# Long attention on eight cores: 32-column value tiles, another beginning and tail, and exponentials that carry their own wait

## The chip, the cores and the metric

The kernel runs as one program on the 8 cores of a Trainium2 chip (two dies of four cores). The metric is the device time of the slowest core, in microseconds (us). Engines are named as in the profile: PE is TensorE's matmuls, PEld its weight loads, DVE is VectorE, ACT is ScalarE, POOL is GpSimd, SP is SyncE, which issues DMAs.

## The reference, cut to what matters

`x` is (2, 8192, 1024). All weights are float32.

```
xn = layernorm(x)                        # no scale, no bias
h  = layernorm(xn) * ln_scale + ln_bias
q, k, v = 16 heads of 64 from (h @ w_down_q.T) @ w_up_q.T, and so on (latent width 512)
q, k = rope(q), rope(k)
s  = softmax(q k^T / 8) v  @ w_out.T + xn          # every query sees all 8192 keys
g  = silu(xn @ base_w.T + base_b + 2 * lora(xn, softmax gate over 8 experts))
return x + s * g
```

## The kernel before, in words

Each core owns 2048 query rows of one batch element and all 8192 key rows of it. One list, ORDER (L330), written out by the generators `_phase1` (L173) and `_steps` (L235), holds every step of the program; each engine's program walks that list and emits its own part of each step, so the order within an engine's queue is the order of the list. PSUM has eight banks: in the first phase two for transposes (t0, t1), four for the down projections (c0 to c3), two for builds (b0, b1). In the second phase banks 0 and 1 hold the scores of even key blocks, 2 and 3 those of odd ones, bank 4 the value sums, bank 5 the denominators, and 6 and 7 are b0 and b1.

**First phase.** 64 tiles of 128 rows of x are loaded by SP into a ring of 12 (`xload`, L1107). DVE takes statistics (`bn`, L773, two instructions a tile, and `agg`, L783), ACT turns them into 1/std (`rsq`, L1024) and writes the normalized tile (`xh`, L1043), PE transposes it (`xt`, L559), DVE copies the transposed tile to SBUF (L811). Each chunk of 512 rows (four tiles, index `i` with quarters `j`) then goes through the down projections `ckv` and, for the core's own first four chunks, `cq` (L568), whose PSUM ACT evacuates. Both down weights are staged as float32 (`wload`, L1114) and scaled by the layernorm scale (`wscale`): `w_dkv` by DVE (L803), `w_dq` by ACT (L1035). `beta` (L544) computes weight times bias, in float32, with 64 one-column matmul records a weight. Beside chunk `i` PE also builds keys and values of the first head pair for chunk `i - 3` (`kp`, `v`, `rot`, and `qp`, `qrot` for queries). The rotary table of a chunk is loaded by SP (`trig`, L1121), which first waits until DVE has used the one three chunks back.

**Second phase.** There are 8 groups `g` (head pairs), 4 query chunks `c` of 512, and 64 key blocks `k` of 128: 2048 steps `i`. A step yields the exponential of block `i` (`exp`, L1076: one ACTIVATE of 128x1024 for the two heads), then the score matmuls of block `i + 2` (`qk`, L631: two 64-row matmuls side by side), then at every even `k` other than 2 and 4 two parts of work pulled from a list (L278), then at odd `k` the sums of a pair of blocks (`av`, L649). A pair's `av` is four 64-column value matmuls into bank 4 (L665), two side by side at a time, and four 32-column matmuls with a tile of ones into bank 5 (L674), all four side by side. `exp` stands behind two wait instructions: the scores are full (L1079), and the sums of six blocks earlier are done (L1081), so that the ring `probs` of six buffers can be written. The pulled parts build keys, values and queries of the next group and compute the feed-forward branch (`lm`, `gmt`, `u`), whose gate and rest (`g`, `e`) go to HBM as `ge_h`. At the end of each query chunk DVE copies banks 4 and 5 (`evac`, L873), PE spreads the denominators (`bc`, L679, float32), DVE copies them, takes four reciprocals (`rcp`, L886) and multiplies (`aomul`, L891); POOL stores the result to `attn_h`.

In the last group there is nothing left to build. Instead the out projection runs three matmuls at a slot (`po`, L728: for each 128 rows `tt` and half `h`, eight matmuls over the eight groups), chunk `c - 1` beside chunk `c`. Chunk 3 is projected after the loop. `atin` (L1167) brings seven groups' attention of a chunk back into `at_buf`, the eighth comes from `aomul`. `gein` (L1181) brings a row tile of gate and rest; DVE multiplies and adds (L1005, L1009), POOL stores 512 KB tiles to `out` (L1278).

Of the kernel before, what the change touches and what calls it, by code (L numbers as in the profile page):

```python
# [172 lines left out]
def _phase1():  # L173
# [20 lines left out]
    yield ("beta", 1)  # L194
    yield ("wscale", 1)
    for i in range(1, 19):
        job = _build_job(0, i - 3) if i >= 3 else []
        for j in range(4):
# [15 lines left out]
            if i == 1 and j == 1:  # L214
                yield ("wscale", 0)
                yield ("beta", 0)
            if i < 15 and j >= 2:
                yield ("bn", 4 * i + 2 * j)
                yield ("bn", 4 * i + 2 * j + 1)
            if i < 15 and j == 3:  # L220
                yield ("agg", i + 1)
            if 2 <= i < 18:
                for kind in ("ckv", "cq") if i < 6 else ("ckv",):
                    _use((kind, i - 2, j), f"c{ckv_slots % 4}")
                    ckv_slots += 1
                    yield (kind, i - 2, j)
# [8 lines left out]
def _steps():  # L235
# [12 lines left out]
    for i in range(NT):  # L248
# [51 lines left out]
        for st in later.pop(i, ()):  # L300
            if st[0] == "po_ready":
# [8 lines left out]
    for p in range(4):  # L310
        yield ("rcp", e, p)
    yield ("aomul", e)
    for part in _po_parts(NCH - 1):
        yield from part


def _po_parts(n):
    out = []
    for j in range(4):
# [3 lines left out]
        if tt + 2 < 16:  # L323
            out[-1].append(("gein", tt + 2))
    if n + 2 < NCH:
        out[-1].append(("atin", n + 2))
# [11 lines left out]
def build_nc():  # L338
# [44 lines left out]
    ones = T("ones", [128, 32], BF16)  # L383
    probs = T("probs", [128, R * 1024], BF16)
# [72 lines left out]
    def ge_in(tt):  # L457
        return k0[:, :].bitcast(F32)[:, 2048 * (tt % 2):
                                     2048 * (tt % 2 + 1)]

    def at_buf(n):
        return v0[:, 4096 * (n % 2):4096 * (n % 2 + 1)]
# [4 lines left out]
    def v_res(g):  # L467
        return v1 if g % 2 else v0[:, :]

# [10 lines left out]
    def bank_bf(b):  # L480
        return psb[:, 1024 * b:1024 * (b + 1)]

    names = (["ph0", "ph1", "wb0", "wb1", "a_ws", "v_bn", "v_agg", "v_nm", "v_ws", "v_c",
# [5 lines left out]
             [f"xld{i}" for i in range(XR)] +  # L489
# [43 lines left out]
    def tensor_program(pe):  # L533
# [8 lines left out]
        for st in ORDER:  # L542
            kind = st[0]
            if kind == "beta":  # L544
# [4 lines left out]
                pe.wait_ge(SEM[f"wb{w}"], 16)  # L549
                for m in range(4):  # L550
                    for k in range(8):
                        i = pe.matmul(  # L552
                            psum(st)[:, m:m + 1],
                            wstage(w)[:, 512 * k + 128 * m:
                                      512 * k + 128 * (m + 1)],
# [767 lines left out]
```

## Time and profile before

| what | value |
|---|---|
| median of 3 runs | 2474.11 us (2472.78 to 2696.71) |
| the profiled execution, its own time | 2473.74 us |
| its span, slowest core (5) | 2472.2 us; the eight cores 2462.9 to 2472.2 |
| mean granted TensorE clock | 0.989 to 0.992 |
| PE, ACT, DVE, POOL busy | 94%, 86%, 41%, 4% |
| exponentials | 2048, first starts at 293.9 us, last at 2426.5 us |

The span runs from the first to the last instruction of a core; 1.5 us of the execution's time lie outside it. Busy shares are of the span. Matmuls are pipelined: a record of 0.39 us overlaps the next one, so what a matmul costs is read from the distance between starts.

### The profile page before, as it was taken

Reading aid. Unit: us, or ns where it says so; the run is one execution under the profiler, and the core shown is the slowest. Engines: PE = TensorE matmul, PEld = TensorE weight load, DVE = VectorE, ACT = ScalarE, POOL = GpSimd, SP = SyncE. Lnnn points to the kernel's source line nnn. Section 1 sums busy time; section 2 is a strip of 40 time slices with the busy share of each in tenths; the row PEclk is TensorE's granted clock in tenths of the full one; section 3 lists DMA queues with packets and bytes.
Section 4 is the critical chain, followed back from the end, with each engine's and each line's share of the span. In section 5 each row is a group of like instructions: output and inputs, shape, how many; then the busy total and the mean of one; then the engine's idle time right before and its main releaser. Section 6 shows DMA issues by size and latency. Waiting matters only on the chain.

```text
span 2472.2 us, 48919 instructions; the slowest of 8 cores (2462.9 to 2472.2 us)
## 1 busy us (share of the span) xinstructions
PE 2324.7 (94%) x17168; PEld 794.9 (32%) x17168; DVE 1005.1 (41%) x1680; ACT 2134.5 (86%) x2299; POOL 98.1 (4%) x164
## 2 busy tenths in 40 slices
PE   5988799999999999999999999999999999989996
PEld 5444333323333323232333233332333233322222
DVE  3578424434344434433343435343434444312223
ACT  2556499999999999898999999999999999999992
POOL 0000100000000000000000000000000000000000
PEclk9999899999999999999999999999999999999997
DMA  8567551222221312222231212221222122232333
GB/s 248 162 190 230 133 110 59 80 67 57 62 71 54 95 46 84 71 54 67 67 97 61 58 50 84 73 64 41 80 63 71 54 67 78 41 93 88 108 95 116
DMA packets 131370, 215.80 MB, mean 87 GB/s; under 512 B 23008, under 2 KB 88032, under 8 KB 129088
## 3 DMA queue, kind: packets, MB, share of 16 engines
q1 hardware_dynamic: 101856, 163.12, 22.1%
q0 software_dynamic: 29280, 49.56, 7.3%
q8 instruction: 147, 2.41, 0.4%
q14 instruction: 87, 0.71, 0.1%
HBM read 178.73 MB, written 41.42 MB: 89 GB/s over the span
## 4 chain that ended last, share of the span: by engine, by line
PE 64%; ACT 20%; issue 7%; DVE 5%; DMA 2%; ACTq 1%; SPq 0%; DVEq 0%; POOL 0%; POOLq 0%
ACT probs L1082 20%; PE ps L643 18%; PE ps L665 16%; PE ps L674 9%; PE ps L624 5%; PE ps L598 4%; PE ps L578 4%; PE ps L739 2%; DVE st_bn L780 2%; PE ps L683 1%; PE ps L715 1%; PE ps L552 1%; PE ps L616 1%; DMA k<-w_dkv_t 1%; PE ps L564 1%
## 5 line engine op out<-in xcount | busy, mean ns | idle before, releaser
L1082 ACT ACTIVATE probs<-ps 128x1024 bf16<-128x1024 f32 x2048 | 1977.0, 1025 | 144.9 <-PE ps L645 68.7
L643 PE MATMUL ps<-qt_d,arena 64*128 64x512 bf16 x1024 | 394.3, 385 | 33.7 <-ACT probs L1082 32.7
L643 PE MATMUL ps<-qt_d,k 64*128 64x512 bf16 x1024 | 395.3, 386 | 18.2 <-ACT probs L1082 16.9
L674 PE MATMUL ps<-probs,ones 128*32 128x512 bf16 x4096 | 410.0, 390 | 0.0
L645 PE MATMUL ps<-qt_d,k 64*128 64x512 bf16 x1024 | 396.5, 388 | 0.0
L645 PE MATMUL ps<-qt_d,arena 64*128 64x512 bf16 x1024 | 396.3, 387 | 0.0
L665 PE MATMUL ps<-probs,arena 128*64 128x512 bf16 x2048 | 319.1, 391 | 0.6 <-ACT probs L1082 0.6
L665 PE MATMUL ps<-probs,v 128*64 128x512 bf16 x2048 | 319.5, 392 | 0.0
L830 DVE TENSOR_TENSOR ab_buf<-ps,trig_r 128x512 bf16<-128x512 f32 x160 | 110.3, 690 | 392.1 <-PE ps L598 292.6
L674 PEld LDWEIGHTS ps<-probs,ones 128*32 128x32 bf16 x4096 | 105.1, 93 | 422.9 <-issue 422.9
L643 PEld LDWEIGHTS ps<-qt_d,arena 64*128 64x128 bf16 x1024 | 94.7, 92 | 308.8 <-issue 298.2
L643 PEld LDWEIGHTS ps<-qt_d,k 64*128 64x128 bf16 x1024 | 94.7, 93 | 285.5 <-issue 271.0
L624 PE MATMUL ps<-wu_d,ckv_in 128*128 128x128 bf16 x2048 | 158.8, 221 | 16.1 <-DVE qt_d L851 16.1
L598 PE MATMUL ps<-ckv_in,wu_d 128*128 128x512 bf16 x512 | 154.8, 384 | 18.6 <-DVE k L851 16.2
L578 PE MATMUL ps<-arena 128*128 128x512 bf16 x640 | 153.5, 388 | 2.1 <-DVE arena L819 2.1
L624 PEld LDWEIGHTS ps<-wu_d,ckv_in 128*128 128x128 bf16 x2048 | 117.7, 98 | 75.5 <-issue 69.1
L950 DVE SCALAR_TENSOR_TENSOR arena<-ps,st_d,ffn_bias 128x512 f32<-128x512 f32 x32 | 24.0, 751 | 233.6 <-PE ps L724 233.6
L890 DVE RECIPROCAL rec_sb<-rec_sb 128x128 f32<-128x128 f32 x128 | 113.0, 921 | 2.6
L966 DVE RECIPROCAL arena<-arena 128x128 f32<-128x128 f32 x128 | 111.2, 917 | 2.6
L665 PEld LDWEIGHTS ps<-probs,v 128*64 128x64 bf16 x2048 | 72.1, 108 | 120.1 <-issue 120.1
L665 PEld LDWEIGHTS ps<-probs,arena 128*64 128x64 bf16 x2048 | 72.1, 108 | 119.2 <-issue 119.2
L832 DVE TENSOR_TENSOR ab_buf<-ps,trig_r 128x512 bf16<-128x512 f32 x160 | 108.8, 680 | 0.0
(96 smaller groups left out, 1673.2 us busy)
## 6 DMA issues: line engine op xcount, KB each, us to landing
ckv_in<-ckv_h SPq DMA_DIRECT2D x112, 512.0 KB, 3.8
arena<-xb SPq DMA_DIRECT2D x80, 512.0 KB, 8.2
trig_r<-trig SPq DMA_DIRECT2D x128, 256.0 KB, 3.0
ge_h<-arena POOLq DMA_DIRECT2D x64, 256.0 KB, 3.9
k<-ge_h SPq DMA_DIRECT2D x16, 1024.0 KB, 6.5
ckv_h<-ckv_in POOLq DMA_DIRECT2D x16, 512.0 KB, 7.8
out<-arena POOLq DMA_DIRECT2D x16, 512.0 KB, 7.1
xnt_h<-arena POOLq DMA_DIRECT2D x4, 1024.0 KB, 8.1
```

Of the source, the lines that this page charges most:

```text
L578: i = pe.matmul(psum(st), w(k)[:, 128 * m:128 * (m + 1)], xhT(cc)[:, 512 * k:512 * (k + 1)], start=(k == 0), stop=(k == 7))
L598: i = pe.matmul(psum(key), wu(g, 0, p), ckv_chunk(g, ch)[:, 512 * p:512 * (p + 1)], start=(p == 0), stop=(p == 3))
L624: i = pe.matmul(psum(key)[:, 128 * j:128 * (j + 1)], ckv_chunk(g, ch)[:, 512 * k + 128 * j: 512 * k + 128 * (j + 1)], wu(g, 1, k), start=( ...
L643: pe.matmul(bank(2 * s), k_res(g)[0:64, 128 * k:128 * (k + 1)], qt(g, 0, 64, c), start=True, stop=True)
L645: pe.matmul(bank(2 * s + 1), k_res(g)[64:128, 128 * k:128 * (k + 1)], qt(g, 64, 128, c), start=True, stop=True).then_inc(SEM[f"s_full{s}"], 1)
L665: pe.matmul(bank(4)[64 * h:64 * (h + 1), :], v_res(g)[:, 128 * (k + t) + 64 * h: 128 * (k + t) + 64 * (h + 1)], prob(2 * j + t, h), start= ...
L674: i = pe.matmul(bank(5)[q:q + 32, :], ones[:, :], prob(2 * j + t, h), start=(k == 0), stop=(k == NK - 2))
L830: v.tensor_tensor(ab(q, 0), psum(key), trig(g, ch, 0), ALU.mult)
L832: v.tensor_tensor(ab(q, 1), psum(key), trig(g, ch, 1), ALU.mult).then_inc(emptied(key)[0], 1)
L890: link(v.reciprocal(rec_sb[:, o], rec_sb[:, o]))
L966: link(v.reciprocal(ffn_r[:, o], ffn_r[:, o]))
L1082: a.activation(probs[:, 1024 * (i % R):1024 * (i % R + 1)], score(i), AF.Exp, scale=0.125).then_inc(SEM[f"s_empty{s}"], 1)
```

## The change

What it does, part by part:

- **Value tiles.** A pair's value sums are eight 32-column matmuls in place of four 64-column ones, in two rounds of four side by side; the ones matmuls behind them stay as they are.
- **Exponentials.** The wait on full scores moves from an instruction of its own into the ACTIVATE; the wait on the sums of six blocks earlier is dropped (the scores waited for were computed behind those sums in PE's order).
- **Beginning.** `w_dkv` is loaded ahead of all x tiles and `w_dq` after the fourth. Scaling of both is done by DVE, `w_dkv` and the copy of its `beta` ahead of the first statistics, `w_dq` ahead of the first transposed tile. `beta` of `w_dq` is in bfloat16 (32 matmuls, the weight cast by POOL), moved to just ahead of the first `cq`. The statistics of later tiles stand one tile in each quarter, where before two stood in each of quarters 2 and 3.
- **Last group.** Chunk 3's projection over the first seven groups (`pp`, 56 matmuls, and DVE's multiply and add of each half tile) runs beside chunk 0 from step 18 on; `atin` 3, then four `gein` (into `cq_keep` and the arena) are issued first.
- **Tail.** After the loop DVE copies only the denominators; the reciprocal is Ln and Exp on ACT; `aomul` reads bank 4; eight matmuls (`pf`) into eight banks add the eighth group; DVE multiplies and does five of the adds, POOL three; SP stores eight half tiles of 256 KB.

The diff, cut to its core:

```diff
@@ _phase1
+    yield ("wload", 1)
     for t in range(12):
         yield ("xload", t)
         if t == 3:
-            yield ("wload", 1)
-        if t == 7:
             yield ("wload", 0)
             yield ("trig", 0)
+    yield ("wscale", 1)
+    yield ("beta", 1)
     for t in range(4):
         yield ("bn", t)
...
     yield ("agg", 1)
-    yield ("beta", 1)
-    yield ("wscale", 1)
+    yield ("wscale", 0)
...
-            if i == 1 and j == 1:
-                yield ("wscale", 0)
-                yield ("beta", 0)
-            if i < 15 and j >= 2:
-                yield ("bn", 4 * i + 2 * j)
-                yield ("bn", 4 * i + 2 * j + 1)
+            if i < 15:
+                yield ("bn", 4 * i + 4 + j)
...
                 for kind in ("ckv", "cq") if i < 6 else ("ckv",):
+                    if kind == "cq" and i == 2 and j == 0:
+                        yield ("beta", 0)
@@ _steps
         if i == 7 * 256:
             yield ("wout",)
-            yield ("atin", 0)
-            yield ("atin", 1)
-            yield ("gein", 0)
-            yield ("gein", 1)
+            for st in (("atin", 3), ("gein", 12), ("gein", 13), ("gein", 14),
+                       ("gein", 15), ("atin", 0), ("gein", 0), ("gein", 1)):
+                yield st
+            after(i + 18, ("pp_ready",))
...
     yield ("bc", e)
-    for p in range(4):
-        yield ("rcp", e, p)
     yield ("aomul", e)
-    for part in _po_parts(NCH - 1):
-        yield from part
+    for q in range(8):
+        yield ("pf", q)
+
+
+def _pp_parts():
+    out = []
+    for tt in range(12, 16):
+        for h in range(2):
+            out += _parts(("pp", tt, h), f"b{h}", 7)
+    out[-1].append(("atin", 1))
+    return out
@@ tensor_program, av
                 for t in range(2):
-                    for h in range(2):
+                    for q in range(4):
                         pe.matmul(
-                            bank(4)[64 * h:64 * (h + 1), :],
-                            v_res(g)[:, 128 * (k + t) + 64 * h:
-                                     128 * (k + t) + 64 * (h + 1)],
-                            prob(2 * j + t, h), start=(k + t == 0),
+                            bank(4)[32 * q:32 * (q + 1), :],
+                            v_res(g)[:, 128 * (k + t) + 32 * q:
+                                     128 * (k + t) + 32 * (q + 1)],
+                            prob(2 * j + t, q // 2), start=(k + t == 0),
                             stop=(k + t == NK - 1))
@@ tensor_program, tail
+            elif kind == "pf":
+                q = st[1]
+                tt, h = 12 + q // 2, q % 2
+                if q == 0:
+                    pe.wait_ge(SEM["v_ao"], 32)
...
+                pe.matmul(po_bank(q), ao_sb[:, 128 * (tt - 12):
+                                            128 * (tt - 11)],
+                          wout[:, 7168 + 512 * h:7168 + 512 * (h + 1)],
+                          start=True, stop=True).then_inc(SEM["p_pe"], 1)
@@ vector_program
+            elif kind == "pf":
...
+                v.wait_ge(SEM["p_pe"], q + 1)
+                v.tensor_tensor(pf_t(q), po_bank(q),
+                                ge[:, 512 * h:512 * (h + 1)],
+                                ALU.mult).then_inc(SEM["v_po"], 1)
+                if q % 2 == 0 or q == 7:
...
+                    v.tensor_tensor(e, pf_t(q), e,
+                                    ALU.add).then_inc(SEM["v_out"], 1)
@@ scalar_program
             elif kind == "exp":
                 i = st[1]
                 s = i % 2
-                a.wait_ge(SEM[f"s_full{s}"], i // 2 + 1)
-                if i >= R:
-                    a.wait_ge(SEM["av"], (i - R) // 2 + 1)
                 a.activation(probs[:, 1024 * (i % R):1024 * (i % R + 1)],
-                             score(i), AF.Exp,
-                             scale=0.125).then_inc(SEM[f"s_empty{s}"], 1)
+                             score(i), AF.Exp, scale=0.125)._wait_ge(
+                                 SEM[f"s_full{s}"], i // 2 + 1).then_inc(
+                                     SEM[f"s_empty{s}"], 1)
+            elif kind == "bc" and st[1] == NT // NK - 1:
+                a.wait_ge(*full(st))
+                link(a.activation(rec_sb[:, :], psum(st), AF.Ln))
+                a.wait_ge(SEM["a_c"], chain[0])
+                a.activation(rec_sb[:, :], rec_sb[:, :], AF.Exp,
+                             scale=-1.0).then_inc(SEM["a_pf"], 1)
@@ sync_program
             elif kind == "atin":
                 n = st[1]
-                if n == 0:
+                if n == 3:
                     sp.wait_ge(SEM["av"], 128 * (NG - 1))
                     sp.wait_ge(SEM["ao0"], 16 * 14)
                     sp.wait_ge(SEM["ao1"], 16 * 14)
...
@@ gpsimd_program
         wu_load(0)
+        gp.wait_ge(SEM["wb0"], 16)
+        gp.tensor_copy(wbeta, wstage(0)).then_inc(SEM["g_cast"], 1)
...
+            elif kind == "pf" and st[1] in (1, 3, 5):
+                q = st[1]
+                tt, h = 12 + q // 2, q % 2
+                e = ge_in(tt)[:, 1024 + 512 * h:1024 + 512 * (h + 1)]
+                gp.wait_ge(SEM["v_po"], q + 1)
+                gp.tensor_tensor(e, pf_t(q), e,
+                                 ALU.add).then_inc(SEM["p_add"], 1)
```

## Rows read from the trace of the kernel before

**Rows 1.** Busy time and instructions of two engines, page, whole span.
```profile
PE 2324.7 (94%) x17168; PEld 794.9 (32%) x17168; DVE 1005.1 (41%) x1680; ACT 2134.5 (86%) x2299; POOL 98.1 (4%) x164
```
**Rows 2.** Line L1082: durations min/median/max in ns, first and last start in us.
```profile
L1082 ACT ACTIVATE probs<-ps x2048: 1001/1024/1089, 293.9 to 2426.5; 128x1024 bf16<-128x1024 f32 x187
```
**Rows 3.** Timeline of PE at 1000 us: start, length in us, engine, line.
```profile
999.69 0.38 PE L665 MATMUL ps<-probs,v 128*64 128x512 bf16 x2
1000.00 0.40 PE L674 MATMUL ps<-probs,ones 128*32 128x512 bf16 x4
...
1003.37 0.62 PE L665 MATMUL ps<-probs,v 128*64 128x512 bf16 x4
...
1004.26 0.39 PE L643 MATMUL ps<-qt_d,k 64*128 64x512 bf16 x1
...
1004.60 0.59 PE L598 MATMUL ps<-ckv_in,wu_d 128*128 128x512 bf16 x2
1005.12 0.39 PE L643 MATMUL ps<-qt_d,k 64*128 64x512 bf16 x1
...
1005.44 0.62 PE L665 MATMUL ps<-probs,v 128*64 128x512 bf16 x4
```
**Rows 4.** Groups by shape, 293 to 2430 us: busy us, mean ns, idle before.
```profile
L624 PE MATMUL ps<-wu_d,ckv_in 128*128 128x128 bf16 x1792 | 139.3, 221 | 7.0 <-DVE qt_d L851 7.0
L598 PE MATMUL ps<-ckv_in,wu_d 128*128 128x512 bf16 x448 | 135.9, 385 | 3.4 <-DVE arena L851 2.4 <-DVE k L851 1.0
...
L1095 ACT ACTIVATE arena<-arena 128x512 f32<-128x512 f32 x32 | 20.3, 633 | 0.0
...
L695 PE MATMUL ps<-ffn_rl,arena 128*128 128x16 bf16 x128 | 5.6, 170 | 0.0
```
**Rows 5.** Timeline: first exponentials, and scores of even blocks in pairs without parts.
```profile
293.89 2.85 ACT L1082 ACTIVATE probs<-ps 128x1024 bf16<-128x1024 f32 x3 [5.43 <-PE ps L645]
...
2168.32 0.37 PE L643 MATMUL ps<-qt_d,arena 64*128 64x512 bf16 x1 [0.24 <-ACT probs L1082]
...
2172.16 0.37 PE L643 MATMUL ps<-qt_d,arena 64*128 64x512 bf16 x1 [0.24 <-ACT probs L1082]
```
**Rows 6.** Timeline of DVE in the beginning.
```profile
17.28 1.29 DVE L780 BATCH_NORM_STATS2 st_bn<-arena 128x6 f32<-128x512 f32 x2 [1.92 <-DMA arena<-xb]
...
39.08 3.26 DVE L807 TENSOR_SCALAR arena<-k,vecs 128x512 bf16<-128x512 f32 x8
```
**Rows 7.** Timeline of PE in the beginning.
```profile
25.01 13.78 PE L552 MATMUL ps<-vecs,k 128*128 128x1 f32 x64 [25.01 <-DMA k<-w_dkv_t]
...
59.07 1.44 PE L578 MATMUL ps<-arena 128*128 128x512 bf16 x3 [2.06 <-DVE arena L819]
```
**Rows 8.** First phase, timeline of DVE: the same copy one chunk apart.
```profile
176.45 0.68 DVE L819 COPY arena<-ps 128x1024 bf16<-128x1024 bf16 x1
...
188.99 0.68 DVE L819 COPY arena<-ps 128x1024 bf16<-128x1024 bf16 x1
```
**Rows 9.** First phase, timeline of PE in two quarters without statistics.
```profile
263.12 1.89 PE L578 MATMUL ps<-arena 128*128 128x512 bf16 x8
...
265.74 1.89 PE L578 MATMUL ps<-arena 128*128 128x512 bf16 x8
```
**Rows 10.** DMA issues, 163 to 251 us: KB each, median us to landing.
```profile
arena<-xb SPq DMA_DIRECT2D x28, 512.0 KB, 7.8
```
**Rows 11.** Last group, timeline of SP: issue of both first `atin`.
```profile
2178.63 0.98 SPq L1175 DMA_DIRECT2D v<-attn_h  x2
```
**Rows 12.** DMA issues, 2150 to 2220 us: KB each, median us to landing.
```profile
v<-attn_h SPq DMA_DIRECT2D x2, 896.0 KB, 7.2
```
**Rows 13.** Timeline behind the loop (the last exponential ends at 2427.6).
```profile
2430.28 1.10 PE L683 MATMUL ps<-den_sb,csumt 128*128 128x512 f32 x2 [1.63 <-DVE den_sb L879]
2431.48 0.69 DVE L884 COPY rec_sb<-ps 128x512 f32<-128x512 f32 x1 [1.35 <-PE ps L683]
...
2462.41 0.53 POOL L1278 DMA_DIRECT2D out<-arena  x1 [5.46 <-DVE arena L1009]
```

More of the change, by code:

```diff
@@ L300, in _steps @@
         for st in later.pop(i, ()):
-            if st[0] == "po_ready":
+            if st[0] == "pp_ready":
+                queue += _pp_parts()
+            elif st[0] == "po_ready":
                 queue += _po_parts(st[1])
@@ L322, in _po_parts @@
             out += _parts(("po", tt, h), f"b{h}", 8)
-        if tt + 2 < 16:
+        if tt + 2 < 12:
             out[-1].append(("gein", tt + 2))
-    if n + 2 < NCH:
-        out[-1].append(("atin", n + 2))
+    if n == 0:
+        out[-1].append(("atin", 2))
     return out
@@ L468, in v_res @@
         return v1 if g % 2 else v0[:, :]
+    wbeta = probs[:, 0:4096]
     def wstage(w):
@@ L488, in build_nc @@
              [f"full_{s}" for s in BANK] + [f"empty_{s}" for s in BANK] +
-             [f"xld{i}" for i in range(XR)] +
+             [f"xld{i}" for i in range(XR)] + ["outd2"] +
+             [f"gep{i}" for i in range(12, 16)] +
              [f"{n}{i}" for n in ("sb", "kin", "trg") for i in range(3)] +
@@ L1011, in vector_program @@
                                 ALU.add).then_inc(SEM["v_out"], 1)
+            elif kind == "pp" and st[3] == 6:
+                _, tt, h, _ = st
+                key = st[:3]
+                ge = ge_in(tt)
+                v.wait_ge(*full(key))
+                if h == 0:
+                    v.wait_ge(SEM[f"gep{tt}"], 16)
+                if tt == 12 and h == 0:
+                    v.wait_ge(SEM["v_ge"], 32)
+                else:
+                    v.wait_ge(SEM["pf"], 2 * (tt - 12) + h)
+                v.tensor_tensor(po_t, psum(key),
+                                ge[:, 512 * h:512 * (h + 1)],
+                                ALU.mult).then_inc(emptied(key)[0], 1)
+                v.wait_ge(*emptied(key))
+                e = ge[:, 1024 + 512 * h:1024 + 512 * (h + 1)]
+                v.tensor_tensor(e, po_t, e, ALU.add).then_inc(SEM["pf"], 1)
+            elif kind == "pf":
+                q = st[1]
+                tt, h = 12 + q // 2, q % 2
+                ge = ge_in(tt)
+                if q == 0:
+                    v.wait_ge(SEM["outd0"], 96)
+                    v.wait_ge(SEM["outd1"], 96)
+                v.wait_ge(SEM["p_pe"], q + 1)
+                v.tensor_tensor(pf_t(q), po_bank(q),
+                                ge[:, 512 * h:512 * (h + 1)],
+                                ALU.mult).then_inc(SEM["v_po"], 1)
+                if q % 2 == 0 or q == 7:
+                    v.wait_ge(SEM["v_po"], q + 1)
+                    if q == 0:
+                        v.wait_ge(SEM["pf"], 8)
+                    e = ge[:, 1024 + 512 * h:1024 + 512 * (h + 1)]
+                    v.tensor_tensor(e, pf_t(q), e,
+                                    ALU.add).then_inc(SEM["v_out"], 1)
     def scalar_program(a):
@@ L1034, in scalar_program @@
                              scale=-0.5).then_inc(SEM["a_rsq"], 1)
-            elif kind == "wscale" and st[1] == 0:
-                a.wait_ge(SEM["wb0"], 16)
-                a.wait_ge(SEM["ph0"], 64)
-                for k in range(8):
-                    i = a.activation(
-                        wdq(k), wstage(0)[:, 512 * k:512 * (k + 1)],
-                        AF.Identity, scale=vecs[:, k:k + 1])
-                i.then_inc(SEM["a_ws"], 1)
             elif kind == "xh":
@@ L1064, in scalar_program @@
                 _, cc, m = st
+                if cc == 0 and m == 0:
+                    a.wait_ge(*emptied(("beta", 0)))
                 a.wait_ge(*full(st))
```

117 lines of the change are left out of this document (85 added, 32 removed).

## The prediction

> **What bounds the kernel now.** I read the page's busy line first: PE 94%, ACT 86% of the span [rows 1]. Neither is a proof, as PE's records overlap. The row of the exponentials comes next: they run from 293.9 to 2426.5 us, so the second phase is 2132 us of the 2472, and 1024 pairs of blocks take 2.08 us each [rows 2]. ACT alone would need less: three exponentials in a row take 2.85 us, each 1.02 long, so the distance between starts is (2.85 - 1.02) / 2 = 0.92, a pair 1.84 [rows 5]. The PE timeline shows the rest. From one pair's value sums to the next with two key parts between them it is 1003.37 to 1005.44, 2.07 us, with no releaser named on any row [rows 3]: PE is the bound in such a pair, ACT idles 0.23. Where a pair pulls nothing, PE waits for ACT ("<-ACT probs") [rows 5]. So the loop is PE's where parts are pulled and ACT's where not.
>
> **How many pairs are PE's.** 448 key matmuls (two parts, two matmuls, a pair) make 224 pairs, 1792 value-build matmuls (eight a pair) another 224 [rows 4]. From the code: 28 query builds give 56, 32 feed-forward halves of nine parts 144, 192 out-projection matmuls at three a slot 64, the spread of denominators 31, rotation or gate parts that share a slot about 30. Sum 773. The others, 250, are empty or hold a single rotation; ACT sets these at 1.84.
>
> **Narrow value tiles.** The second round of two wide matmuls starts at 999.69, the ones matmuls at 1000.00, 0.31 later; two full matmuls last 0.59 where one lasts 0.38, so 512 columns stream in 0.21 [rows 3]. The other 0.10 stands where the tile form changes. From value sums to scores it is 1004.26 - 1003.37 = 0.89: three rounds of 0.21, two changes of form, and 0.06 left for the wide tiles' weight loads. With 32-column value tiles the two groups have one form, so one 0.10 goes, and 0.01 to 0.03 of the weight loads. I take 0.12 us a PE pair. The eight narrow matmuls need two rounds of 0.21, as the four wide ones; the ones row shows that four narrow ones, with four streams, take one round's time [rows 3]. Bounds: the trace has no 32-column tile reloaded while it runs. Above, 0.14; below, 0.02, as in the rival on matmul overhead, and beyond it a loss, as in the last rival. 773 x 0.12 = 93. ACT's 1.84 is not reached: 2.07 - 0.12 = 1.95. At the 32 chunk ends PE holds a second group in the same stretch, 32 x 0.12 = 4. Minus 97.
>
> **Exponentials.** The dropped wait was always met and the other moves. In a PE pair this gives nothing, ACT has 0.1 of slack. In runs of empty pairs, two pairs take 2172.16 - 2168.32 = 3.84 in place of 3.68 [rows 5]: a ring of exponential, scores, sums, scores, exponential over two pairs. Narrow tiles take 0.12 out of it and the own wait perhaps 0.06 (one instruction less; bounds 0 to 0.1), which reaches ACT's 3.68. About 43 such pairs remain in the last group: 43 x 0.08 = 3.4. Against it, 32 feed-forward exponentials of 0.63 (half a microsecond of ACT each) [rows 4] meet less slack, which I put at 3 lost. Together 0; bounds -10 to +6.
>
> **Beginning.** Now `w_dkv` lands at 25.01, beta runs 13.8 to 38.8, and the first projection starts at 59.07 behind the second beta [rows 7]. After: 2 MB less stand ahead of `w_dkv`. x tile 3, 2 MB in, is used at 17.28 [rows 6], so I put its landing at 16. Beta ends at 30. But DVE's queue now holds beta's copy ahead of the first statistics, so these start at 30, not 10: four tiles of 1.25, aggregate, table load and shift bring the first normalized tile to 39.5. DVE then does four more tiles (to 43.4), scales `w_dq` (3.3) [rows 6], to 46.7, and in the next chunk copy and statistics in turn, 4 x 0.62 + 3 x 1.24 + 0.15, to 53.1. First projection 53.3, 6 us earlier. The second beta, 13.8, becomes 32 matmuls of one column, 0.025 to 0.06 each, behind the first projections; POOL's cast of the weight (unseen here; 4 to 15 us for 4096 elements a partition) begins at some 37 and has until 53. Bounds 0 to -10.
>
> **Statistics one a quarter.** A chunk's period is 12.54 [rows 8]; a quarter without statistics takes 2.62 [rows 9], four 10.5. DVE's own work in a chunk is 12.54 less its waits of 2.3, 10.3, so evenly spread it nearly fits under PE. But SP issues the x tiles only after the rotary table's wait, in the middle of a chunk, and the first is now wanted by its statistics in quarter 0 of the next, two and a half quarters (6.6 us) later instead of four and a half, where a tile takes 7.8 at the median of its burst of four [rows 10] (the first about 6). I expect 11.0: seven such chunks give 10.8, the two before some 3, and the first, with `cq`, are PE's already: 0 to 5. I take 14 in all; bounds 0 and 22.
>
> **Last group.** 56 matmuls more: 19 slots that were empty, at 1.84, now hold three matmuls: 2.07 + 0.21 = 2.28 by rows 3, 2.16 with narrow tiles, so 19 x 0.32 = plus 6. And a new wait: PE meets the first `pp` at step 20, 21.5 us into the group (ten pairs of 1.9, 1.3 for the chunk end and its spread, one exponential; the group starts at 2155.9), and waits there for `atin` 3. That one waits in SP for the last stored attention of group 6 and is issued at 2178.63 [rows 11], 22.7 in; it lands 5 to 7 us on (two took 7.2 at the median [rows 12]), at 28.5. The scores and sums of all later blocks stand behind it in PE's queue, so ACT starves: 7 us, and 1 for the half clock that may follow an idle PE. DVE's late feed-forward work sets that store, and it gets no faster. Plus 8, bounds 2 and 14.
>
> **Tail.** From the last exponential's end, 2427.6, to the span's end now 44.6. After: sums 0.8 to 2428.6, one copy to 2429.4, spread 1.1 [rows 13] to 2430.6, Ln and Exp 0.7 each with their waits to 2432.3, `aomul` to 2433.1, first `pf` 0.6 at the lower clock to 2433.8. DVE: eight multiplies and five adds, 0.62 each, 0.17 more where one waits for the other: 8.9, to 2442.7. POOL's last add is done about 2442 (unseen; 1 to 3 us). Now the last store is issued by POOL at 2462.41 [rows 13], lands 2.9 later at the least, and 6.7 us follow in which POOL's queue closes. POOL stores no longer last, so its closing starts at 2442 and ends at 2448.7; SP's last half tile lands about 2447. End 2448.8: minus 23.4, bounds -16 and -28.
>
> **Sum.** -97 + 0 - 6 - 14 + 6 + 8 - 23.4 = -126.4. From the profiled execution, 2473.74 (span 2472.2 and 1.5 around it; 0.4 under the median), this gives 2347.3.
>
> **Rivals.** (1) Each matmul has a fixed cost that rounds do not hide. Eight matmuls of 16 columns take 5.6 / 16 = 0.35 in all, 0.17 of it one record, so 0.025 a matmul [rows 4]. Four more a pair are 0.10, the saving falls to 0.02: loop -16 instead of -97, time 2347.3 + 81 = 2428. Against it, the ones row: four matmuls last 0.40 together, a single one 0.39 [rows 3]. The Trainium skill, TensorEngine Tiling, Performance Considerations (Instruction Overhead), speaks for this rival: about 60 cycles of overhead a matmul, however short. By that rule, laid on four more matmuls, the time is that of this rival; the 0.40 of the four so far speaks against it. Chance 0.07. (2) The drain belongs to each group and not to the change of form: saving 0.01 to 0.02, the same 2428; chance 0.05, since the two wide rounds, one form with new weights, show none between them. (3) The change does not do what it says at its ends: the beginning gains nothing for DVE's blocked queue, statistics stall on x tiles, the new wait in the last group costs 14: 2347.3 + 6 + 14 + 6 = 2373. For it: the leads counted above. Chance 0.14. (4) Slower: a 32-column tile has to empty before it takes new weights. Then rounds stand 0.39 + 0.10 apart in place of 0.21, and value sums and ones take 3 x 0.49 = 1.47 in place of 0.89 in all 1024 pairs: plus 594, and without the forecast's 97, near 3040. It turns the result from 0.03 a pair on (the other parts give 29 us). Against it: the wide tiles are reloaded between their rounds, and the four of them last 0.62, not 0.87 [rows 3]. Chance 0.02.
>
> **How the numbers follow.** The forecast's case has 0.72. Its own range, with 0.10 to 0.14 a pair and the parts' bounds, is 2325 to 2372; rival 3 ends near 2385, the overhead cases at 2428, of which I leave most out. Range 2318 to 2400. A measurement here tells 2% from no change, that is 2425 and 2524: faster 0.90 (forecast, rival 3, and a third of the overhead cases), within 2% 0.07, slower 0.03.
>
> **What would show it.** Pairs with two parts 1.95 apart and the ones matmuls 0.21 to 0.22 behind the second narrow round (0.31: rival 2; value rounds 0.3 apart: rival 1; 0.49: rival 4). Empty pairs at 1.84. First projection near 53. Chunk period near 11.0, and DVE idle with x tiles as the releaser if rival 3. One wait of PE for `v<-attn_h` of some 7 us near 21 us into the last group. From the last exponential to the end 21 us. Wrong would be: the saving a pair under 0.08, or PE losing its clock in the loop.

## The result, and the profile of the changed kernel

The changed kernel takes 2340.86 us (median of 4 runs, 2337.78 to 2360.43), the kernel before 2474.48 beside it: ratio 0.9478, 95% interval 0.9427 to 0.953. The forecast was 2347.3, so the gain is 7 us larger than forecast. The profiled execution took 2337.78 us, with a span of 2336.2. In some executions the cores of one die are granted a lower clock and take longer; the ratios leave these out, so where a ratio and a median disagree the ratio is the number to read.

The busy line of the page, against [rows 1]:

```profile
PE 2191.0 (94%) x21232; PEld 765.6 (33%) x21232; DVE 1013.0 (43%) x1696; ACT 2114.4 (91%) x2293; POOL 103.3 (4%) x164
```

PE issues 4064 matmuls more and is busy 134 us less; it still reads 94%. ACT's share went from 86% to 91% for the same exponentials. The chain that ended last, followed back from the last instruction, has shifted from PE to ACT (before: PE 64%, ACT 20%):

```profile
ACT 53%; PE 36%; DVE 5%; DMA 3%; issue 3%; SPq 0%; DVEq 0%; POOL 0%; ACTq 0%; POOLq 0%
```

The row of the exponentials on the page (busy us, mean ns | idle before) with the two rows behind value sums and ones:

```profile
L1163 ACT ACTIVATE probs<-ps 128x1024 bf16<-128x1024 f32 x2048 | 1959.1, 1031 | 67.1 <-PE ps L673 50.9
...
L702 PE MATMUL ps<-probs,ones 128*32 128x512 bf16 x4096 | 400.1, 380 | 0.0
...
L693 PE MATMUL ps<-probs,v 128*32 128x512 bf16 x4096 | 316.8, 386 | 0.0
```

The first exponential starts at 275.15 (293.9 before), the last ends at 2314.6 (2427.6 before). That cuts the span in three:

| stretch | before | after | difference | forecast |
|---|---|---|---|---|
| to the first exponential | 293.9 | 275.2 | -18.7 | -20 |
| first exponential to the end of the last | 2133.7 | 2039.5 | -94.2 | -83 (-97, 0, +6, +8) |
| last exponential to the end of the span | 44.6 | 21.6 | -23.0 | -23.4 |

These are the slowest cores. Over the eight cores of this execution the first exponential starts between 268.3 and 275.2, so a difference of two or three us in that start says little.

**The loop.** PE's timeline at 1000 us, against [rows 3]:

```profile
999.23 0.62 PE L693 MATMUL ps<-probs,v 128*32 128x512 bf16 x8
999.67 0.39 PE L702 MATMUL ps<-probs,ones 128*32 128x512 bf16 x4
1000.00 0.39 PE L671 MATMUL ps<-qt_d,k 64*128 64x512 bf16 x1
...
1000.32 0.62 PE L652 MATMUL ps<-wu_d,ckv_in 128*128 128x128 bf16 x8
...
1001.19 0.62 PE L693 MATMUL ps<-probs,v 128*32 128x512 bf16 x8
1001.64 0.39 PE L702 MATMUL ps<-probs,ones 128*32 128x512 bf16 x4
1001.96 0.39 PE L671 MATMUL ps<-qt_d,k 64*128 64x512 bf16 x1
```

Eight narrow matmuls last 0.62, as four wide ones did. The ones matmuls stand 0.45 behind the start of the first value round, and in the single records 0.216 behind the second; before it was 0.31. From value sums to scores it is 0.77, was 0.89. The pair with eight value-build matmuls takes 999.23 to 1001.19, 1.96.

I sorted the pairs of the slowest core, those at the ends of a query chunk left out, by what they pull, from one pair's value sums to the next one's (us, the median where no mean is named, with the count):

| pair pulls | before | after |
|---|---|---|
| eight value-build matmuls | 2.08 (219) | 1.96 (219) |
| two key matmuls | 2.06 (215) | 1.94 (215) |
| feed-forward parts | 2.06 (95) | 1.94 (95) |
| three out-projection matmuls | 2.28 (63) | 2.16 (81) |
| one rotation (mean) | 1.864 (74) | 1.738 (74) |
| nothing (mean) | 1.850 (118) | 1.758 (99) |

The upper four lose 0.12 each. The last two rows are the surprise: empty pairs and pairs with one rotation, which I had said ACT sets, lose 0.09 and 0.13 too.

**Beginning.** PE's timeline (against [rows 7]) and two rows of DVE's:

```profile
17.43 13.78 PE L580 MATMUL ps<-vecs,k 128*128 128x1 f32 x64 [17.43 <-DMA k<-w_dkv_t]
...
54.14 3.57 PE L606 MATMUL ps<-arena 128*128 128x512 bf16 x8 [0.77 <-DVE arena L869]
57.51 1.03 PE L580 MATMUL ps<-beta_bf,probs 128*128 128x1 bf16 x32
```

```profile
31.31 0.16 DVE L846 COPY vecs<-ps 128x4 f32<-128x4 f32 x1 [10.67 <-PE ps L580]
31.42 4.85 DVE L825 BATCH_NORM_STATS2 st_bn<-arena 128x6 f32<-128x512 f32 x8
```

Beta waits for its weight until 17.43 instead of 25.01, and DVE's statistics stand behind beta's copy for 10.67 us, as forecast. The first projection starts at 54.14, was 59.07. The second beta costs 1.03.

**First phase.** The copy of [rows 8], one chunk apart:

```profile
163.95 0.68 DVE L869 COPY arena<-ps 128x1024 bf16<-128x1024 bf16 x1
...
174.62 0.68 DVE L869 COPY arena<-ps 128x1024 bf16<-128x1024 bf16 x1
```

The period is 10.67, was 12.54, and no row of DVE between them names an x tile as releaser. Two later chunks take 11.58 and 11.77, and there DVE does wait for x tiles. From 57 to 275 us it does so seven times for 4.1 us together, 1.1 at the longest:

```profile
DVE st_bn L825 <- DMA arena<-xb: 4.1, 7, 1.1
```

The seven chunks from 163.95 on take 76.7 us, 10.95 each.

**Last group.** Issues of POOL and SP, and PE's timeline:

```profile
2058.11 0.54 POOL L1367 DMA_DIRECT2D attn_h<-ao_sb  x1
...
2063.16 0.38 SPq L1265 DMA_DIRECT2D v<-attn_h  x1
```

```profile
2069.90 1.44 PE L783 MATMUL ps<-arena,v 128*128 128x512 bf16 x3 [7.85 <-DMA v<-attn_h]
2071.27 0.60 PE L671 MATMUL ps<-qt_d,arena 64*128 64x512 bf16 x1
...
2071.81 1.05 PE L693 MATMUL ps<-probs,arena 128*32 128x512 bf16 x8
```

The last store of group 6 goes out at 2058.11, its load is issued 5.05 later and lands 6.7 later still; PE stands 7.85. Then its granted clock is 1.2 GHz of 2.4 until 2073.1: eight value matmuls take 1.05 where they take 0.62.

**Tail**, last exponential's end at 2314.6, against [rows 13]:

```profile
2317.80 0.60 ACT L1169 ACTIVATE rec_sb<-ps 128x512 f32<-128x512 f32 x1 [3.19 <-PE ps L711]
2318.49 0.63 ACT L1171 ACTIVATE rec_sb<-rec_sb 128x512 f32<-128x512 f32 x1
...
2320.27 3.57 PE L766 MATMUL ps<-arena,ao_sb 128*128 128x512 bf16 x8 [2.57 <-DVE ao_sb L947]
...
2321.82 0.69 DVE L1101 TENSOR_TENSOR cq_keep<-arena,cq_keep 128x512 f32<-128x512 f32 x1 [0.17 <-DVE arena L1093]
...
2323.27 1.26 POOL L1389 TENSOR_TENSOR cq_keep<-arena,cq_keep 128x512 f32<-128x512 f32 x1 [13.06 <-DVE arena L1093]
2323.82 1.26 DVE L1101 TENSOR_TENSOR cq_keep<-arena,cq_keep 128x512 f32<-128x512 f32 x1
...
2330.89 0.69 DVE L1101 TENSOR_TENSOR arena<-arena 128x512 f32<-128x512 f32 x1
```

DVE's last add ends at 2331.6, SP's last half tile lands at 2333.7. POOL's queue, whose last store now lies far ahead, closes with an instruction of its own, which starts at 2328.5 and takes 7.5 us; its end at 2335.9 ends the span:

```profile
L1399 POOLq DRAIN  x1: 7460/7460/7460, 2328.5 to 2328.5; - x1
```

POOL's last add runs inside it, until 2329.64; from there the closing takes 6.3.

### The profile page after: what moved, and what is told of

Same layout as the page of the kernel before. It is cut to its first block, busy times and chain, and to the rows that moved or that the text cites. A ratio compares the mean times of both kernels' runs of the same rounds, so it can differ in the third digit from the quotient of the medians.

```text
span 2336.2 us, 52955 instructions; the slowest of 8 cores (2325.6 to 2336.2 us)
## 1 busy us (share of the span) xinstructions
PE 2191.0 (94%) x21232; PEld 765.6 (33%) x21232; DVE 1013.0 (43%) x1696; ACT 2114.4 (91%) x2293; POOL 103.3 (4%) x164
## 4 chain that ended last, share of the span: by engine, by line
ACT 53%; PE 36%; DVE 5%; DMA 3%; issue 3%; SPq 0%; DVEq 0%; POOL 0%; ACTq 0%; POOLq 0%
ACT probs L1163 52%; PE ps L671 9%; PE ps L693 8%; PE ps L606 4%; PE ps L702 3%; PE ps L783 3%; PE ps L626 2%; PE ps L652 2%; PE ps L711 1%; DMA arena<-xb 1%; DVE st_bn L825 1%; PE ps L743 1%; DVE rec_sb L941 1%; PE ps L592 1%; PE ps L580 1%
## 5 line engine op out<-in xcount | busy, mean ns | idle before, releaser
L702 PE MATMUL ps<-probs,ones 128*32 128x512 bf16 x4096 | 400.1, 380 | 0.0
L693 PE MATMUL ps<-probs,v 128*32 128x512 bf16 x4096 | 316.8, 386 | 0.0
L693 PE MATMUL ps<-probs,arena 128*32 128x512 bf16 x4096 | 316.1, 385 | 0.7 <-ACT probs L1163 0.7
L702 PEld LDWEIGHTS ps<-probs,ones 128*32 128x32 bf16 x4096 | 110.4, 97 | 112.1 <-issue 1.5
L693 PEld LDWEIGHTS ps<-probs,v 128*32 128x32 bf16 x4096 | 62.0, 94 | 120.5 <-issue 120.5
L1142 ACT ACTIVATE ckv_in<-ps,vecs 128x512 bf16<-128x512 f32 x64 | 43.9, 686 | 63.4 <-PE ps L606 63.4
```

Source lines behind the costliest of these rows:

```text
L693: pe.matmul(bank(4)[32 * q:32 * (q + 1), :], v_res(g)[:, 128 * (k + t) + 32 * q: 128 * (k + t) + 32 * (q + 1)], prob(2 * j + t, q // 2), s ...
L702: i = pe.matmul(bank(5)[q:q + 32, :], ones[:, :], prob(2 * j + t, h), start=(k == 0), stop=(k == NK - 2))
```

## The experiments

Ratios are to the kernel before on the same chip (2474 to 2476 us).

### Which part of the change does what

**narrow_only**: before, with the narrow value tiles alone.

```diff
-                    for h in range(2):
+                    for q in range(4):
...
-                            bank(4)[64 * h:64 * (h + 1), :],
+                            bank(4)[32 * q:32 * (q + 1), :],
...
-                            prob(2 * j + t, h), start=(k + t == 0),
+                            prob(2 * j + t, q // 2), start=(k + t == 0),
```

> The kernel before with 32-column value tiles alone. Theory A (the narrow tiles give all of the loop's saving, the own wait nothing): the pair with two parts goes from 2.06 to 1.94 us, the loop from 2132 to about 2026 us (the changed kernel's loop, 2038, less 14 for its extra matmuls and its new wait, plus 2), time 2367. Theory B (the 10 us that the first seven groups saved beyond the forecast come from the exponential's own wait): the same 1.94 a PE pair, but the loop only down to 2036, time 2377. Rival (matmul overhead): 2455.

Ratio 0.963 [0.9609, 0.965], 92 us off. The loop went from 2133.7 to 2040.1, 93.6 less; PE's pairs are at 1.94 and 1.96. Its empty pairs hardly moved, mean 1.839 (before 1.850): what they lose in the changed kernel is not from the tiles. Taken pair by pair against the kernel before, the 670 pairs of the first seven groups that hold PE work of two parts lose 66 us, 0.10 each in the mean where the median is 0.12; the 63 with three out-projection matmuls lose 7.5, the rotation pairs 5.7, the chunk ends with their first pairs and spreads 11, and empty pairs 1.4.

**own_wait_only**: before, with the exponential's own wait alone.

```diff
-                a.wait_ge(SEM[f"s_full{s}"], i // 2 + 1)
-                if i >= R:
-                    a.wait_ge(SEM["av"], (i - R) // 2 + 1)
...
-                             score(i), AF.Exp,
-                             scale=0.125).then_inc(SEM[f"s_empty{s}"], 1)
+                             score(i), AF.Exp, scale=0.125)._wait_ge(
+                                 SEM[f"s_full{s}"], i // 2 + 1).then_inc(
+                                     SEM[f"s_empty{s}"], 1)
```

> The kernel before with the exponential's own wait alone (both wait instructions gone). Theory A: PE's pairs stay at 2.06 and 2.08, only runs of empty pairs in the last group shorten (3.84 to 3.68 for two): 3 to 4 us, time 2471. Theory B: 10 us or more also outside the last group, time 2460 to 2464. From the scores' end to the start of a waiting exponential it should be 0.04 us in place of 0.16.

Ratio 0.9939 [0.9918, 0.9961]: 15 us off (10 to 20), where my sum had 0. PE's pairs stayed at 2.06 and 2.08. The 118 empty pairs went from a mean of 1.850 to 1.760, 10.6 us in all. Of these, 7.8 are lost in the first seven groups, where an empty pair stands alone between PE's pairs (median 1.773, now 1.657), and 2.8 in the last group, where they stand in runs. PE's timeline of such a run, scores of even blocks, against the two of [rows 5]:

```profile
2162.94 0.37 PE L643 MATMUL ps<-qt_d,arena 64*128 64x512 bf16 x1 [0.24 <-ACT probs L1079]
...
2164.83 0.37 PE L643 MATMUL ps<-qt_d,arena 64*128 64x512 bf16 x1 [0.29 <-ACT probs L1079]
...
2166.66 0.37 PE L643 MATMUL ps<-qt_d,arena 64*128 64x512 bf16 x1 [0.24 <-ACT probs L1079]
```

Two pairs take 3.72 in place of 3.84. In the records the time from the end of a block's scores to the start of the exponential that waited for them is 0.157 before and 0.041 here (medians of the some 800 that waited in each). That is 0.116 less for each turn of the ring of exponential and scores. In a run one exponential in four waits, so the 0.116 comes off two pairs, and 3.84 - 3.72 = 0.12; a pair that stands alone loses the whole of it, 1.773 - 1.657 = 0.116.

**after_wide** and **after_two_waits**: the changed kernel with one of the two undone; the diffs are those above with the signs turned.

> The changed kernel with 64-column value tiles as before. Theory A: PE pairs back at 2.06, the loop 95 to 105 us longer, time 2436 to 2446. Theory B: 90 to 95 longer, 2431 to 2436. The beginning (first exponential at 275) and the tail (21.6 behind the last exponential) stay as in the changed kernel.

Ratio 0.9871 [0.9811, 0.9931], and pairs back at 2.06 and 2.08. Its three fastest executions take 2435 to 2437 us against 2340.86, so the narrow tiles are worth about 95 in the changed kernel. One of its pairs, with the ones 0.55 behind the first value round:

```profile
1000.48 0.62 PE L693 MATMUL ps<-probs,v 128*64 128x512 bf16 x4
1001.03 0.40 PE L702 MATMUL ps<-probs,ones 128*32 128x512 bf16 x4
1001.37 0.39 PE L671 MATMUL ps<-qt_d,k 64*128 64x512 bf16 x1
...
1002.54 0.62 PE L693 MATMUL ps<-probs,v 128*64 128x512 bf16 x4
```

> The changed kernel with both wait instructions in front of each exponential as before. Theory A: 3 us longer, 2344. Theory B: 10 to 13 us longer, 2351 to 2354, and in the first seven groups pairs that hold nothing or one rotation go from 1.75 back to 1.83 while PE's pairs stay at 1.94.

2354.53 us, ratio 0.9513 [0.9498, 0.9528]: 13.7 us lost again. Empty pairs are at 1.842 (1.758 with the own wait), rotation pairs at 1.778 (1.738), PE's pairs unmoved in the median. Of the 13.7 the 99 empty pairs are 99 x 0.084 = 8.3 (7.2 of it in the first seven groups) and the 74 rotation pairs 3; the rest lies in the means of PE's pairs (those with a query part 1.985 against 1.952, with key matmuls 2.015 against 2.002). On the page its exponentials are busy and idle 2042.9 us together, against 2026.2 above:

```profile
L1166 ACT ACTIVATE probs<-ps 128x1024 bf16<-128x1024 f32 x2048 | 1968.7, 1025 | 74.2 <-PE ps L673 51.5
```

### Which of the two wait instructions costs

**one_wait_instr**: before, the wait on `av` dropped, the other left in front.

```diff
-                if i >= R:
-                    a.wait_ge(SEM["av"], (i - R) // 2 + 1)
```

> The kernel before with the wait on the sums of six blocks earlier dropped, the wait on full scores still an instruction of its own. Theory: what the own wait saved is latency from the scores' end to a waiting exponential, 0.16 us with two instructions, 0.04 with none; each instruction is about half of it. Then here 0.10, empty pairs 1.80 to 1.82 (1.85 before, 1.76 with none), time 2466 to 2470. Rival: the dropped wait alone mattered (the sums arrive late): 2461, as with the own wait. Rival: only the move into the ACTIVATE matters (wait queue): 2474.

2470.52 us, ratio 0.9983 [0.9973, 0.9993]; scores to exponential 0.101, empty pairs 1.823.

**sums_wait_ahead**: before, the wait on `av` kept as an instruction in front, the wait on the scores in the ACTIVATE.

```diff
-                a.wait_ge(SEM[f"s_full{s}"], i // 2 + 1)
                 if i >= R:
                     a.wait_ge(SEM["av"], (i - R) // 2 + 1)
...
-                             score(i), AF.Exp,
-                             scale=0.125).then_inc(SEM[f"s_empty{s}"], 1)
+                             score(i), AF.Exp, scale=0.125)._wait_ge(
+                                 SEM[f"s_full{s}"], i // 2 + 1).then_inc(
+                                     SEM[f"s_empty{s}"], 1)
```

> The kernel before with both waits kept, but the one on the sums of six blocks earlier stands first, as an instruction, and the one on full scores is in the ACTIVATE. Theory (only what stands behind the arrival of the scores costs; a wait long met costs nothing ahead of it): latency 0.04 us and 2461 us, as with the own wait alone. Rival (every wait instruction costs its 0.055 us wherever it stands): latency 0.10, 2468 to 2471.

2463.19 us, ratio 0.9956 [0.9943, 0.9969]; scores to exponential 0.042. A met wait that stands ahead of the late one costs nothing in it; each instruction that still has to be run once the scores are there costs some 0.057 (0.157, 0.101, 0.042 for two, one and none behind their arrival). Between this kernel and `own_wait_only`, 0.9956 and 0.9939, the intervals overlap.

### Is it the change of form, or the group?

**both_wide**: before, with the ones matmuls made 64 columns wide like the value tiles, so that they need two rounds and have the value tiles' form.

```diff
-    ones = T("ones", [128, 32], BF16)
+    ones = T("ones", [128, 64], BF16)
...
-                            bank(5)[q:q + 32, :], ones[:, :],
-                            prob(2 * j + t, h), start=(k == 0),
-                            stop=(k == NK - 2))
+                            bank(5)[64 * h:64 * (h + 1), :], ones[:, :],
+                            prob(2 * j + t, h), start=(k + t == 0),
+                            stop=(k + t == NK - 1))
```

(The matrix that spreads the denominators is changed to match.)

> The kernel before with the ones matmuls 64 columns wide too, in two rounds of two: one tile form for value sums and ones, but one round of 512 columns more (the spreading matrix is changed to fit, so the computation is the same). Theory (a change of tile form costs 0.10 us): four rounds of 0.215 and one change in place of three rounds and two, PE pairs 0.215 - 0.10 = 0.11 to 0.12 longer than before, 2.18, time 2474 + 773 x 0.115 = 2560. Rival (each group drains, whatever its form): 0.215 longer, 2.28, time 2640. Between value sums and ones the starts stand 0.215 apart by the theory, 0.31 by the rival.

2559.7 us, ratio 1.0351 [1.0333, 1.0368].

```profile
1001.86 0.62 PE L663 MATMUL ps<-probs,v 128*64 128x512 bf16 x4
1002.32 0.60 PE L671 MATMUL ps<-probs,ones 128*64 128x512 bf16 x4
1002.85 0.39 PE L641 MATMUL ps<-qt_d,k 64*128 64x512 bf16 x1
...
1003.17 0.60 PE L596 MATMUL ps<-ckv_in,wu_d 128*128 128x512 bf16 x2
...
1004.03 0.62 PE L663 MATMUL ps<-probs,v 128*64 128x512 bf16 x4
```

The ones stand 0.46 behind the value group, two rounds of 0.21 and the weight loads, with no 0.10 between. From value sums to scores it is 0.99: one round more than before is 0.21, one change of form less is 0.10, and 0.89 + 0.21 - 0.10 = 1.00. A drain that belonged to each group would have left it at 1.10.

### Statistics and the wait in the last group

**after_stats_old**: the changed kernel with two tiles' statistics in each of quarters 2 and 3 again.

```diff
-            if i < 15:
-                yield ("bn", 4 * i + 4 + j)
+            if i < 15 and j >= 2:
+                yield ("bn", 4 * i + 2 * j)
+                yield ("bn", 4 * i + 2 * j + 1)
```

> The changed kernel with two tiles of statistics in quarters 2 and 3 as before. Theory: the chunk's period in the first phase goes from 10.67 back to 12.5 for seven chunks and some less for the others: 14 us longer, first exponential at 289 in place of 275, time 2355. Rival (the shorter period came from the x tiles' and weights' new order): 0 to 3 us.

2355.43 us, ratio 0.9518 [0.9503, 0.9534]: 14.6 us lost. The first exponential starts at 288.8 instead of 275.2 and the period is 12.54 again:

```profile
155.16 0.69 DVE L870 COPY arena<-ps 128x1024 bf16<-128x1024 bf16 x1 [0.73 <-PE ps L593]
...
167.71 0.69 DVE L870 COPY arena<-ps 128x1024 bf16<-128x1024 bf16 x1 [0.73 <-PE ps L593]
```

**after_pp26**: the changed kernel with the new parts eight steps later, `after(i + 26, ("pp_ready",))` for `after(i + 18, ...)`.

> The changed kernel with chunk 3's early projection ready at step 26 of the last group in place of 18. Theory: PE's 7.85 us wait for the attention of seven groups at 2062 us goes (8 steps are 7.4 us), and with it the half clock behind it: 7 to 9 us less, 2332 to 2334. Rival (that time was slack that later steps take back, or the late start spills into chunk 1 and delays its projection): 0 to 3 us less.

2331.68 us, ratio 0.9424 [0.9408, 0.944]: 9.2 less than the changed kernel. The last group's exponentials take 264.5 instead of 273.3. What is left of the wait, with no lower clock behind it:

```profile
2073.98 0.81 PE L783 MATMUL ps<-arena,v 128*128 128x512 bf16 x3 [0.54 <-DMA v<-attn_h]
2074.72 0.39 PE L671 MATMUL ps<-qt_d,arena 64*128 64x512 bf16 x1
```

### Versions that beat both

**best1** adds to `after_pp26` a beginning in another order and all adds of the tail on DVE.

```diff
-        if t == 3:
+        if t == 7:
...
-    yield ("wscale", 1)
-    yield ("beta", 1)
     for t in range(4):
         yield ("bn", t)
...
+    yield ("wscale", 1)
+    yield ("beta", 1)
...
-    yield ("wscale", 0)
...
                     if kind == "cq" and i == 2 and j == 0:
+                        yield ("wscale", 0)
                         yield ("beta", 0)
```

> The changed kernel with three more edits: early projection at step 26; in the beginning the second weight loaded behind the eighth x tile, the first four tiles' statistics ahead of the scaling and of beta's copy on VectorE, the second weight scaled only ahead of its beta; in the tail all eight adds on VectorE, none on GpSimd. Theory: 7.5 less in the last group, 8 to 9 less in the beginning (first projection at 45 to 46 us in place of 54.1), 2 to 3 less in the tail (VectorE's adds take 1.25 us beside GpSimd's and 0.69 alone, and GpSimd's closing starts earlier): 2341 - 19 = 2322. Rival (x tiles arrive too late for the earlier statistics; the first phase is held at its later chunks): 2330.

2326.66 us, ratio 0.9404 [0.9388, 0.942]. The first projection starts at 47.6 instead of 54.1, but the first exponential at 273.9 instead of 275.2: five of the 6.5 us were given back. By the medians of the eight cores (271.7 against 271.5, and 274.0 in `after_pp26`, whose beginning is that of the changed kernel) all of it was. PE's timeline shows a first place:

```profile
47.61 2.69 PE L606 MATMUL ps<-arena 128*128 128x512 bf16 x7 [0.98 <-DVE arena L869]
50.13 0.94 PE L580 MATMUL ps<-beta_bf,probs 128*128 128x1 bf16 x32
54.25 3.57 PE L606 MATMUL ps<-arena 128*128 128x512 bf16 x8 [3.18 <-DVE arena L856]
```

PE waits 3.18 us for the scaling of the second weight (L856), which stands in DVE's queue behind statistics that had themselves waited for x tile 8:

```profile
41.53 1.29 DVE L825 BATCH_NORM_STATS2 st_bn<-arena 128x6 f32<-128x512 f32 x2 [4.25 <-DMA arena<-xb]
```

The next eight matmuls take 3.57, at a granted clock of 1.2 GHz (1.89 at the full clock [rows 9]). That the wait brought the lower clock is not shown: the first eight projections of the changed kernel take 3.57 as well, behind a wait of 0.77. The tail went from 21.6 to 18.2: POOL, with nothing to add, has closed by 2310.1, and the span of 2324.1 ends with the landing of SP's last store at 2323.8.

**best2** moves that scaling ahead of tile 8's statistics.

```diff
+                if i == 1:
+                    yield ("wscale", 0)
...
-                        yield ("wscale", 0)
```

> As best1, but the second weight is scaled on VectorE ahead of the statistics of tile 8, for which VectorE waited 4.25 us in best1, and no longer ahead of the first query projection, for which PE waited 3.2 us. Theory: that wait goes and part of the half clock behind it: the second chunk's first copy at 67 us in place of 71, first exponential 3 to 5 us earlier, time 2322. Rival (the start is given back later, at x tiles that SP issues behind the table's wait): 2326, as best1.

2325.05 us (2322.76 to 2327.29), ratio 0.9399 [0.9385, 0.9413], 15.8 less than the changed kernel. The stall is gone and the first exponential starts at 271.5 (median of the cores 269.4), but four of the later chunks take 11.2 to 12.0 in place of 10.67. DVE waits for x tiles eight times there, 6.3 us together; why they come late was not tried. `best1` and `best2` can't be told apart by their times.

## Why the prediction was right, and where it was not

**Narrow tiles, -97: right in the mechanism, and in part by luck in the size.** 0.12 a PE pair in the medians, 93.6 in the loop of `narrow_only`, about 95 by `after_wide`. The mechanism is the one read from [rows 3]: the change of form, 0.10, which `both_wide` took away from the other side. But the size came out because two misses nearly cancel. In the mean the two-part pairs lose 0.10, not 0.12, some 14 us less over 670 pairs, and rotation pairs, empty pairs and the last pairs of chunks, for which the forecast had nothing, give back some 10. The Trainium skill, TensorEngine Tiling, Tiling Modes (Key Properties), says that a change of tiling mode drains the engine and a change of tile does not; the traces agree, with 0.10 us for the one and next to nothing for the other.

**Rivals 1, 2 and 4 fall.** In the records the second narrow round starts 0.23 behind the first, where rival 4 had 0.49 and rival 1 had 0.3. Eight narrow matmuls last 0.62, as four wide ones did, so four more matmuls a pair add no time. The Trainium skill, TensorEngine Tiling, Performance Considerations (Instruction Overhead), gives each matmul an overhead of about 60 cycles. By the 0.62 it does not add up over matmuls that run side by side here. Rival 2 wanted the ones 0.31 behind the round; they are at 0.216.

**Exponentials, 0: this step failed.** It failed at "The others, 250, are empty or hold a single rotation; ACT sets these at 1.84", from which nothing was subtracted, and only the "about 43" empty pairs of the last group were priced. Measured, the own wait is worth 13.7 us. Its size was half right (0.06 with bounds 0 to 0.1; it is 0.116 for a waiting exponential), its reach wrong. "In a PE pair this gives nothing" holds in the medians (1.94 and 1.96 with and without). But in the first seven groups an empty pair stands alone between PE's pairs, took 1.77 before and not 1.84, and is set by the ring of exponential and scores, latencies included: it loses the whole 0.116 (1.776 in `after_two_waits`, 1.660 in the changed kernel). With the narrow tiles pairs with one rotation join them. In the last group, where empty pairs stand in runs, the forecast held: they come to 1.83 each, ACT's pace. The forecast's "3 lost" at feed-forward exponentials can't be seen: pairs with such parts are at 1.94. The Trainium skill, Perfetto Trace Analysis, Per-engine timelines (DVE / Act Engine Instruction), tells how the own wait could do this: an instruction with a wait is decoded and waits in a queue of the engine. The 0.041 against 0.101 and 0.157 agrees with it; the inside of that path was not tried.

**Beginning, -6: right in its mechanism, -4.9** (54.14 for 53.3). The blocked DVE queue and the second beta came as priced; the cast of the weight took 3.6 us, just under its bounds of 4 to 15. The first normalized tile was forecast at 39.5, and PE meets it at 40.52: `w_dkv` landed at 17.4 where 16 was forecast, which is more than the whole miss.

**Statistics, -14: right.** 14.6 by `after_stats_old`. The seven chunks take 10.95 each, forecast 11.0. A chunk without such a wait has 10.67, and the x tiles, the term I had charged half a microsecond a chunk for, are late in some chunks and hardly in others: 4.1 us of waits in all, and none on any core in `after_stats_old`. Rival 3's second part, the whole gain lost to them, falls by the same rows.

**Last group, +6 and +8.** Eighteen more out-projection pairs at 2.16 in place of empty ones, in the last group now at a mean of 1.82, are 18 x 0.34 = 6, as forecast. The wait was forecast as 7 with 1 for the clock; it is 7.85, and 9.2 with all that hangs on it by `after_pp26`. So rival 3's third part falls as well.

**Tail, -23.4: -23.0, from steps that missed both ways.** The first final matmul starts 5.7 behind the last exponential's end, forecast 5.6. DVE's last add ends at 17.0, forecast 15.1: three of its adds, each beside one of POOL's, last 1.25 and not 0.62. It did not matter, since POOL's closing ends the span: POOL's last add ends at 15.0 (forecast 14.4), and from there the closing takes 6.3 (forecast 6.7).

**Sum.** -136.0 measured between the profiled executions against -126.4, a difference of -9.6. The steps give -13.7 for the exponentials, -0.6 statistics, +1.1 beginning, 0 and +1.2 in the last group, +2 tiles and +0.4 tail, together -9.6. Each comes from a pair of kernels and is good to a microsecond or two, so that they close to the digit is luck. Only the exponentials are off by more than 2 us.

## What to carry to other kernels

Give neighbouring groups of matmuls one tile form: the cost is in the change of form, not in the number of matmuls, as long as these fill rounds side by side. Put the wait that comes last into the instruction that needs it, and waits that are met anyway ahead of it; before pricing such an edit at nothing, count the places where neither engine is full, since there two engines that take turns are set by their latencies and not by the busier one. When work is moved ahead, ask who needs its result and when: eight steps more of lead were worth 9 us, and a first projection 6.5 us earlier gave 1.3 us at most by the end of the phase.

## What the runs showed of the hardware

- **A VectorE add beside a GpSimd add.** Alone, the add of 128x512 float32 from SBUF takes 0.68 to 0.69. Beside POOL's of 1.26 it takes 1.25 to 1.26, and it ends 0.55 behind POOL's end: 2323.27 + 1.26 = 2324.53 and 2323.82 + 1.26 = 2325.08. DVE's multiply with one operand in PSUM stays at 0.68 beside it (2325.60, with POOL's add from 2325.82). The Trainium skill, SBUF — State Buffer, Terms, says that the two share a port pair that one holds for its whole instruction while the other is blocked. The 0.55 agrees with it; half speed for both was not told apart. With all eight adds on DVE each operation starts 0.60 behind the one before (`best2`), and the tail is 3.3 us shorter, also because POOL's closing no longer stands in it:

```profile
2315.04 0.68 DVE L1103 TENSOR_TENSOR arena<-arena 128x512 f32<-128x512 f32 x1
2315.64 0.68 DVE L1094 TENSOR_TENSOR arena<-ps,arena 128x512 f32<-128x512 f32 x1
...
2316.24 0.68 DVE L1103 TENSOR_TENSOR arena<-arena 128x512 f32<-128x512 f32 x1
2316.84 0.68 DVE L1094 TENSOR_TENSOR arena<-ps,arena 128x512 f32<-128x512 f32 x1
2317.44 1.28 DVE L1103 TENSOR_TENSOR arena<-arena 128x512 f32<-128x512 f32 x2
```

- **What a wait instruction costs once its wait is met**: some 0.057 us each on ScalarE (0.157 with two of them, 0.101 with one, 0.041 with none), and nothing where it stands ahead of a later wait.
- **GpSimd's queue takes 6.3 to 6.6 us to close once the engine is idle** (6.6 before, 6.3 after counted from the end of its last add, 6.3 in `best1` and `best2`, where it closes 14 us ahead of the span's end). Where GpSimd works or stores last, the whole of it stands behind that work.
